# Inputs and result laid out by partition on the host, without transposes of context and weights on the chip

**Trace summary.** One profiled execution on the slowest core, in us unless ns is written; L12 is line 12 of the kernel. 1 busy time (PEld: TensorE's weight loads), 2 busy tenths in 40 slices (PEclk: granted clock), 3 DMA queues, 4 the chain that ended last, 5 costly groups with the idle time before them and its releaser, 6 DMA issues.

```text
span 494.2 us, 11017 instructions
## 1 busy us (share of the span) xinstructions
PE 453.3 (92%) x3724; PEld 341.0 (69%) x3724; DVE 358.1 (72%) x930; ACT 287.7 (58%) x559; POOL 319.0 (65%) x525
## 2 busy tenths in 40 slices
PE   6859888999999999999999999899989997899996
PEld 5646555676677777677767877686858775687674
DVE  4657877899988878968656747775766756877864
ACT  2424566766787774565674476536664477446452
POOL 7895889898868676546934584547635573446553
PEclk9988999999999999999999999999999999999999
DMA  6340000040101000020000000000000000000000
GB/s 164 79 140 2 0 3 3 1 119 5 56 3 57 1 1 0 1 55 0 2 1 0 2 1 1 0 0 0 0 0 1 2 1 0 23 1 23 0 23 21
DMA packets 19353, 9.80 MB, mean 20 GB/s; under 512 B 6535, under 2 KB 18792, under 8 KB 19304
## 3 DMA queue, kind: packets, MB, share of 16 engines
q1 hardware_dynamic: 18584, 9.04, 6.9%
q10 hardware_dynamic: 720, 0.13, 0.2%
HBM read 8.12 MB, written 1.05 MB: 19 GB/s over the span
## 4 chain that ended last, share of the span: by engine, by line
PE 49%; POOL 18%; DVE 14%; issue 13%; ACT 4%; POOLq 1%; ACTq 0%; DVEq 0%
PE PS L1774 9%; PE PS L1776 9%; PE PS L1775 8%; POOL HLO L618 3%; DVE work L1382 2%; PE PS L1700 2%; PE PS L1694 2%; PE PS L1930 2%; DVE work L1387 2%; PE PS L1689 2%; PE PS L1662 2%; PE PS L1734 2%; POOL rs L437 1%; DVE RDT L1135 1%; PE PS L1677 1%
## 5 line engine op out<-in xcount | busy, mean ns | idle before, releaser
L618 POOL TENSOR_TENSOR HLO<-work,HHI 128x512 fp32r<-128x512 f32 x111 | 143.1, 1292 | 128.2 <-ACT HHI L869 124.8
L876 ACT ACTIVATE work<-PS 128x512 f32<-128x512 f32 x112 | 66.8, 596 | 91.1 <-PE PS L1776 88.4
L1382 DVE TENSOR_TENSOR work<-work,PS 128x512 f32<-128x512 f32 x104 | 71.0, 683 | 57.3 <-ACT work L876 32.3
L1387 DVE TENSOR_TENSOR work<-PS,work 128x512 f32<-128x512 f32 x112 | 77.2, 691 | 19.2 <-POOL HLO L618 10.8
L869 ACT ACTIVATE HHI<-work 128x512 fp32r<-128x512 f32 x111 | 69.8, 629 | 29.3 <-DVE work L1387 29.1
L1099 DVE TENSOR_REDUCE nmax<-PS 128x4 f32<-128x512 f32 x64 | 42.2, 683 | 8.3 <-PE PS L1662 7.9
L738 ACT ACTIVATE EX<-PS 128x512 f32<-128x512 f32 x64 | 35.0, 603 | 12.3 <-PE PS L1677 12.1
L1774 PE MATMUL PS<-HHI,W0H_down 128*128 128x512 f32 x72 | 35.0, 485 | 0.2
L1774 PE MATMUL PS<-H2H,W0H_gate 128*128 128x512 f32 (+1 forms) x72 | 32.0, 444 | 0.7 <-ACT work L876 0.7
L1930 PE MATMUL PS<-CWT,sel 128*128 128x512 bf16 (+1 forms) x68 | 26.5, 390 | 6.5 <-DVE work L1382 6.0
L1774 PE MATMUL PS<-H2H,W0H_up 128*128 128x512 f32 (+1 forms) x72 | 29.2, 406 | 2.9 <-DVE work L1387 2.9
(11 more groups left out here) (355 smaller groups left out, 1204.3 us busy)
## 6 DMA issues: line engine op xcount, KB each, us to landing
X<-in_x_dram SPq DMA_DIRECT2D x4, 256.0 KB, 5.2
raw<-in_L_ffn_e_gate_dram SPq DMA_DIRECT2D x1, 1024.0 KB, 5.5
raw<-in_L_ffn_e_up_dram SPq DMA_DIRECT2D x1, 1024.0 KB, 7.2
out_dram<-X SPq DMA_DIRECT2D x3, 256.0 KB, 2.3
raw<-in_L_ffn_We_gate_dram SPq DMA_DIRECT2D x1, 512.0 KB, 4.0
raw<-in_L_ffn_We_up_dram SPq DMA_DIRECT2D x1, 512.0 KB, 3.9
raw<-in_L_ffn_We_down_dram SPq DMA_DIRECT2D x1, 512.0 KB, 4.1
ctx_nat<-in_ctx_dram SPq DMA_DIRECT2D x1, 462.0 KB
```

What stands on the lines that cost most here:

```text
L618: pool.tensor_tensor(HLO[t][:], HH[k % 2][:], HHI[t][:].bitcast(F32), ALU.subtract).then_inc(m_sem["lo"], 1)
L876: act.activation(SG[c % 2][:], PS[:, c % 2, :], ACT.Silu).then_inc(S["silu"], 1)
L1382: dve.tensor_tensor(SG[c % 2][:], SG[c % 2][:], PS[:, 4, :], ALU.mult).then_inc(S["scaled"], 1)
L1387: dve.tensor_tensor(HH[c % 2][:], PS[:, 2 + c % 2, :], SG[c % 2][:], ALU.mult).then_inc(S["hid"], 1)
```

**Timings so far.**

| what | value |
|---|---|
| median of 3 runs | 496.0 us (495.77 to 497.8) |
| span of the profiled execution | 494.2 us |
| TensorE (PE) busy | 453.3 us, 92% |
| VectorE (DVE) busy | 358.1 us, 72% |
| GpSimd (POOL) busy | 319.0 us, 65% |
| ScalarE (ACT) busy | 287.7 us, 58% |
| DMA packets | 19353, of which 18792 under 2 KB |
| the chain that ended last | PE 49%, POOL 18%, DVE 14%, issue 13% |

**Computes.**

```
x = x + tanh(g_xattn[0]) * L0_xattn(layernorm(x), ctx, ctx, Wq, bq, Wk, bk, Wv, bv, Wo, bo)
    # Q = q @ Wq.T + bq; K = k @ Wk.T + bk; V = v @ Wv.T + bv; 16 heads, each sees every 16th of 77 rows; @ Wo.T + bo
x = x + tanh(g_ffn[0]) * L0_ffn(layernorm(x), ...)
    # rmsnorm, self-attention with 16 heads, rmsnorm, router, best 2 of 8 experts (256 wide) and a shared one
x = x + tanh(g_xattn[1]) * L1_xattn(layernorm(x), ctx, ...)
    # similarities of tokens and context, hq_hat = A @ ctx, features @ W_qv
x = x + tanh(g_ffn[1]) * L1_ffn(layernorm(x), ...)
    # router @ Wg.T, best 2 of 16 experts (64 wide): (silu(x @ We_gate.T) * (x @ We_up.T)) @ We_down.T, and a shared one
```

**Modification.** The host brings every input into the order in which it lies on the chip (partition first), and turns context, cross-attention weights, second router and second mixture's weights. Each tensor becomes one or two transfers; eight columns of parameters become one. The context comes twice: turned, and (after the tokens) as it was. The result leaves with the partition first and the host reorders it. The second mixture's weights are copied by ScalarE and subtracted by VectorE straight from `raw`; the transfer of its last part now waits for the third subtraction instead of the third turn.

```diff
-    TURN_AT = [(0, 4), (0, 14), (0, 15), (0, 16), (0, 17), (1, 0), (1, 1), (1, 2), (1, 3), (1, 5)]
+    TURN_AT = [(0, 4), (0, 14), (0, 15), (0, 16), (0, 17), (1, 0), (1, 1), (1, 2), (1, 3)]
...
-                sp.dma_start(X[:, g * GB:(g + 1) * GB, :], a["x"][g * GB:(g + 1) * GB].rearrange("b s d -> s b d")).then_inc(x_in[g], 16)
+                sp.dma_start(X[:, g * GB:(g + 1) * GB, :], a["x"][:, g * GB:(g + 1) * GB, :]).then_inc(x_in[g], 16)
...
-                sp.dma_start(ctx_nat[:, at, :], a["ctx_1024"][at].rearrange("b s d -> s b d")).then_inc(ctx_in[k], 16)
-            for i, n in enumerate(("Wk", "Wv")):
-                sp.dma_start(w_nat[:, i, :], a["L0_xattn_" + n]).then_inc(wkv_in, 16)
+                sp.dma_start(ctx_t[:, at, :], a["ctx_turned"][:, at, :]).then_inc(ctx_in[k], 16)
+            sp.dma_start(w_nat[:, 0:2, :], a["cross_weights"][:, 0:2, :]).then_inc(wkv_in, 16)
...
+            sp.dma_start(ctx_nat[:], a["ctx_1024"]).then_inc(nat_in, 16)
...
-                    sp.wait_ge(turn_ps, 3)
+                    sp.wait_ge(turn_lo, 3)
+                sp.dma_start(r[:, 0:NC1 + 2, :], a["second_" + n]).then_inc(raw_in[3 + k], 16)
...
             def turn(t):
                 def go():
-                    act.wait_ge(turn_ps, t + 1)
...
-                        act.activation(W1H[t // 3][:, c0:c1, :], PS[:, turn_bank(t), 0:(c1 - c0) * P].rearrange("p (c f) -> p c f", f=P),
-                                       ACT.Copy).then_inc(turn_hi, 1)
+                    if t % 3 == 0:
+                        act.wait_ge(raw_in[3 + t // 3], 16)
+                    c0, c1 = TURNS[t % 3]
+                    act.activation(W1H[t // 3][:, c0:c1, :], raw[(t // 3 + 1) % 2][:, c0:c1, :], ACT.Copy).then_inc(turn_hi, 1)
...
-                    dve.tensor_tensor(W1L[t // 3][:, c0:c1, :], PS[:, turn_bank(t), 0:(c1 - c0) * P].rearrange("p (c f) -> p c f", f=P),
+                    dve.tensor_tensor(W1L[t // 3][:, c0:c1, :], raw[(t // 3 + 1) % 2][:, c0:c1, :],
                                       W1H[t // 3][:, c0:c1, :].bitcast(F32), ALU.subtract).then_inc(turn_lo, 1)
...
-            def turn_context(k):
-                pe.wait_ge(ctx_in[min(k, 1)], 16)
-                for j in range(4):
-                    ins = pe.transpose(PS[:, 1 + k, j * TC:(j + 1) * TC], ctx_nat[:, 4 * k + j, :], identf[0:TC, 0:TC])
-                ins.then_inc(pre_ps, 1)
-            def turn_output_weights():
...
-            keep_going(3, PS[:, 7, 0:P])
-            turn_context(0)
...
-            def turn(t):
-                def go():
...
-                    for c in range(c0, c1):
-                        ins = pe.transpose(PS[:, bank, (c - c0) * P:(c - c0 + 1) * P], raw[(t // 3 + 1) % 2][:, c, :], identf[:])
-                    ins.then_inc(turn_ps, 1)
...
-    out = nc.dram_tensor("out_0_dram", (B, P, D), _mybir.dt.float32, kind="ExternalOutput").ap()
+    out = nc.dram_tensor("out_0_dram", (P, B, D), _mybir.dt.float32, kind="ExternalOutput").ap()
```

More of the change, by code:

```diff
@@ L41, with heads_of @@
 SELECT_AT = (3, 6, 9)
+NC0 = E0 * F0 // P
+NC1 = E1 * F1 // P
+def heads_of(j):
+    return range(8 * (j // 2) + j % 2, 8 * (j // 2) + 8, 2)
 def build(nc, a, out):
-    NC0 = E0 * F0 // P
-    NC1 = E1 * F1 // P
     TURNS = [(0, 4), (4, 8), (8, 10)]
-    TURN_AT = [(0, 4), (0, 14), (0, 15), (0, 16), (0, 17), (1, 0), (1, 1), (1, 2), (1, 3), (1, 5)]
+    TURN_AT = [(0, 4), (0, 14), (0, 15), (0, 16), (0, 17), (1, 0), (1, 1), (1, 2), (1, 3)]
     RB = ((4, 5, 7, 5), (5, 5, 5, 5))
@@ L76, in build @@
         tg = sb("tg", [P, 4])
-        bq_c, bk_c, bv_c, n1w, n2w, w1_c, w2s, w3s = (
-            sb(n, [P, 1]) for n in ("bq_c", "bk_c", "bv_c", "n1w", "n2w", "w1_c", "w2s", "w3s"))
+        columns = sb("columns", [P, 8])
+        bq_c, bk_c, bv_c, n1w, n2w, w1_c, w2s, w3s = (columns[:, k:k + 1] for k in range(8))
         bo_r = sb("bo_r", [P, D])
@@ L84, in build @@
         wr0 = sb("wr0", [P, E0])
-        wr1_nat = sb("wr1_nat", [E1 + 1, D])
         wr1 = sb("wr1", [P, E1 + 1])
@@ L133, in build @@
             QS = [sbe(f"QS{u}", [P, H, SLOT], BF16) for u in range(NQS - 1)]
-            w_t = sbe("w_t", [P, 3, D])
+            w_t = w_nat[:, 0:3, :]
+            short_lived = sbe("short_lived", [P, 3, D])
             BQ = sbe("BQ", [P, P])
@@ L204, in build @@
         x_in = [sem(f"x_in{g}") for g in range(G)]
-        ctx_in = [sem(f"ctx_in{k}") for k in range(2)]
+        ctx_in, nat_in = [sem(f"ctx_in{k}") for k in range(2)], sem("nat_in")
         raw_in = [sem(f"raw_in{k}") for k in range(6)]
         halved = sem("halved")
-        turn_ps, turn_hi, turn_lo = sem("turn_ps"), sem("turn_hi"), sem("turn_lo")
+        turn_hi, turn_lo = sem("turn_hi"), sem("turn_lo")
         consts, pool_c, dve_c = sem("consts"), sem("pool_c"), sem("dve_c")
-        tg_ready, pre_ps, pre_sb = sem("tg_ready"), sem("pre_ps"), sem("pre_sb")
+        tg_ready = sem("tg_ready")
         out_done = sem("out_done")
@@ L238, in first_of_expert @@
             return c % MOE[m]["per"] == 0 if c < MOE[m]["n"] else (m == 1 and c == MOE[m]["n"])
-        def turn_bank(t):
-            return (7, 5)[TURN_AT[t][0]]
         def mixtures(eng, chunks, first_steps, second_steps, matching):
@@ L266, in side, with turns @@
             return g % 2 if m == 0 else 0
-        def turns(g, turn, n=10):
-            return [(c, turn(t)) for t, (of, c) in enumerate(TURN_AT[:n]) if of == g]
+        def turns(g, turn):
+            return [(c, turn(t)) for t, (of, c) in enumerate(TURN_AT) if of == g]
         def routed(p):
@@ L284, in by_chunk @@
             return made
-        def heads_of(j):
-            return range(8 * (j // 2) + j % 2, 8 * (j // 2) + 8, 2)
         def batches(slot_of, first, last):
@@ L322, in _ @@
             sp.dma_start(bo_r[:], row(a["L0_xattn_bo"], P)).then_inc(gates_in, 16)
[L323 to L326, removed]
+            smalls = [(bsim_c[:], row(a["L1_xattn_b_sim"], P)), (bqv_r[:], row(a["L1_xattn_b_qv"], P))]
             for to, what in smalls:
                 sp.dma_start(to, what).then_inc(small_in, 16)
[L329 to L338, removed]
+            sp.dma_start(wqkv[:], a["self_weights"][:, 0:3 * D]).then_inc(wb_in, 16)
+            sp.dma_start(wo[:], a["self_weights"][:, 3 * D:4 * D]).then_inc(wb_in, 16)
             sp.dma_start(wr0[:], a["L0_ffn_router_w"]).then_inc(wr_in, 16)
@@ L344, in _ @@
                     sp.wait_ge(halved, 1)
[L345 to L354, removed]
+                sp.dma_start(r[:], a["first_" + n]).then_inc(raw_in[k], 16)
+            sp.dma_start(wr1[:], a["second_router"]).then_inc(wr_in, 16)
+            sp.dma_start(wqv[:], a["matching_weights"]).then_inc(wqv_in, 16)
             for k, n in enumerate(KINDS):
@@ L359, in _ @@
                 else:
-                    sp.wait_ge(turn_ps, 3)
[L361 to L367, removed]
+                    sp.wait_ge(turn_lo, 3)
+                sp.dma_start(r[:, 0:NC1 + 2, :], a["second_" + n]).then_inc(raw_in[3 + k], 16)
             for g in range(G - 1):
                 sp.wait_ge(m_sem["x"], G + g + 2)
-                sp.dma_start(out[g * GB:(g + 1) * GB].rearrange("b s d -> s b d"), X[:, g * GB:(g + 1) * GB, :]).then_inc(out_done, 16)
+                sp.dma_start(out[:, g * GB:(g + 1) * GB, :], X[:, g * GB:(g + 1) * GB, :]).then_inc(out_done, 16)
             for k in range(2):
@@ L374, in _ @@
                 at = slice(B - GB + 2 * k, B - GB + 2 * k + 2)
-                sp.dma_start(out[at].rearrange("b s d -> s b d"), X[:, at, :]).then_inc(out_done, 16)
+                sp.dma_start(out[:, at, :], X[:, at, :]).then_inc(out_done, 16)
             sp.wait_ge(out_done, 16 * (G + 1))
@@ L459, in bias_group @@
                 pool.tensor_tensor(Xg, Xg, tgbo[:].unsqueeze(1).broadcast_to([P, GB, D]), ALU.add).then_inc(a_sem["bias"], 1)
-            pool.wait_ge(bias_in, 16 * 3)
-            pool.tensor_copy(BQ[:], bq_c[:].broadcast_to([P, P])).then_inc(a_sem["bq"], 1)
+            pool.wait_ge(bias_in, 16)
+            pool.tensor_copy(BQ[:], bq_c.broadcast_to([P, P])).then_inc(a_sem["bq"], 1)
             for u in range(NKS):
@@ L534, in halves_of_weights @@
                     if c == 0:
-                        pool.wait_ge(raw_in[k], 32)
+                        pool.wait_ge(raw_in[k], 16)
                     step(pool.tensor_copy(W0H[k][:, at, :], raw[k % 2][:, at, :]))
@@ L647, in context @@
                 def context(j):
+                    pool.wait_ge(nat_in, 16)
                     pool.wait_ge(c_sem["hq"], g + 1)
@@ L665, in _ @@
         def _(act):
[L667 to L670, removed]
+            act.dma_start(columns[:], a["columns"]).then_inc(bias_in, 16)
+            act.dma_start(w_nat[:, 2:4, :], a["cross_weights"][:, 2:4, :]).then_inc(wa_in, 16)
             for s in at_one["act"]:
                 act.sem_inc(s, 1)
[L675 to L685, removed]
             def folded_keys(g):
@@ L711, in _ @@
```

(110 more changed lines are left out.)

4 lines of the change are left out of this document (removed).

**After the run.** The kernel needs nearly the same time, 0.35% less.

The changed kernel took 494.61 us (median of 10 runs, 494.02 to 495.39) against 496.0 us: a ratio of 0.9965, 95% interval 0.9954 to 0.9976. It is faster by 0.35%, which the prediction counted as "within 0.5%".

What follows compares the result with a forecast made beforehand. The prediction took GpSimd's chain to bound the start and TensorE most of the middle, with VectorE fuller from 194 to 213 us. Sum: 496.0 - 0.2 - 3.1 - 0.1 = 492.6 us, range 490.0 to 495.3.

Steps and rivals of the forecast that it cites:

- within 0.5%: Whole kernel: the case that the time changes by no more than 0.5% either way, chance 0.31.
- 3.1 us in the middle: 178 to 228 us: net gain from taking the second mixture's weight and router turns out of TensorE's stream, about 3.1 us.
- 0.2 us at the start: To about 36 us: wider packets bring x sooner, but GpSimd's chain keeps all its steps; gain 0.2 us.
- 0.1 us at the end: End of the kernel: the last result transfer has wider packets and may save 0.1 us.
- the most likely case, faster by over 0.5%: Whole kernel: the changed kernel is faster by more than 0.5%, chance 0.64.
- 3.4 us of turns: Middle, TensorE's stream: 30 turns of 0.11 us each, 3.3 us, and 0.1 us for the router.
- 0.7 us of a wait: Middle: one wait of 0.7 us, of the turns for VectorE, goes too.
- 1 us where VectorE is the fuller engine: 194 to 213 us: VectorE keeps its subtractions, removed turns only become waits for it; 1 us taken off the gain.
- the failed step: Start, to about 36 us: context turns run beside GpSimd's chain, so removing them changes nothing there; x sooner gives 0.2 us.
- the known dip at 35 to 40 us: Start: granted clock 0.50 there after TensorE idled about 3 us; the dip was expected to stay, counted as 0.
- The strongest way to slower: Before 36 us: TensorE, idler, stays at half clock another 5 us or more; with the middle's gain eaten, 498.5 us.

**Why the prediction was right in the middle and wrong at the start.**

The prediction was 492.6 us, 3.4 us faster, made of 3.1 us in the middle, 0.2 us at the start and 0.1 us at the end. It measured 494.61 us, 1.4 us faster by the medians and 1.7 us by the spans. The time lies in the range (490.0 to 495.3), but the most likely case, faster by over 0.5%, did not come.

**Main cause, shown.** Taking the 30 turns of the second mixture's weights and the router's out of TensorE's stream wins 3.24 us (from 1.61 us behind at the first chunk of the first mixture to 1.63 us ahead behind the turns); that part alone, put into the kernel before, won 3.25 us in the same chunks and ran at a ratio of 0.9926. About half of it was lost at the start, where the first self-attention sequence began 1.79 us later (37.73 instead of 35.94 us), since TensorE, without its turns, ran at half clock from about 12.4 to 15.9 us and x landed 1.0 us later. With x in its old layout, fillers in TensorE's gap and a late context transfer, it began at 35.87 us and the whole gain was kept: 3.20 us at the last output copy, ratio 0.9918.

**The middle: right, 3.1 us forecast, 3.24 measured.** The terms were 3.4 us of turns and 0.7 us of a wait, less 1 us where VectorE is the fuller engine; the 1 us came out at 0.9 (4.1 - 3.24). Between 196 and 207 us, where VectorE was full, nothing was won, as forecast. One thing was missed that could have spoilt it: VectorE's subtractions got 3.3 us longer in sum (8.7 instead of 5.4 us). No loss shows from it. A likely reason, not tried by itself, is that they no longer stand behind TensorE's turns: TensorE's 0.7 us wait for a subtraction is gone.

**The start: the failed step is that the turns of the context run beside GpSimd's chain, so that taking them away costs nothing, and that x comes 0.2 us sooner.** The 0.2 us to be won was 1.8 us lost. Two things replace it.

First, those turns kept TensorE at work, mostly by pushing its next products and fillers back: with them gone these ended at 8.55 instead of 10.83 us, while the product after them came 0.85 us later. TensorE idled 3.59 us instead of 0.44, was busy 0.55 instead of 3.56 of 4 us (8 to 12 us), and the next 4 us were granted 0.57 instead of 1.00. The prediction had looked for that only at the known dip at 35 to 40 us. TensorE's keys and values of group 1 then came late, VectorE did the statistics behind them late, and GpSimd, which before never waited for them, began its second scales at 19.10 instead of 17.44 us. The half clock put 0.80 us between GpSimd's first and second scales (5.74 instead of 4.94 us); with nothing but fillers added to the changed kernel it was 4.89 us.

Second, x did not land sooner with wider packets but 1.0 us later (7.17 instead of 6.14 us), and the first scales came 0.86 us later. With x in its old layout beside everything else of the change it landed at 5.63 us.

The two lie side by side and can't be priced one by one. With x early and the half clock left, the first self-attention sequence began at 37.13 us, 0.60 us earlier: VectorE, sooner ready, waited the longer for TensorE. With the clock held from 12 to 16 us and x late (7.66 us) it began at 37.41 us, 0.32 us earlier. With both mended it began at 35.87 us, 1.86 us earlier, and the loss of 1.79 us was gone.

**Why x landed later is half open.** With the transfers behind it held back until it had landed, x in wide packets came at 5.56 us; in narrow packets with the others running, at 5.63 us. So in these traces it takes both, wide packets of x and company on the DMA engines. Each landing is read from one execution, and three kernels with wide packets and company spread over 0.5 us (7.17, 7.3 and 7.66 us). Which transfer it is was not tried.

**The strongest way to slower** named the right mechanism, TensorE idler and so longer at half clock, but expected it as an extension of the dip at 35 us. That one stayed and only moved with the chain (0.63 from 35 to 40 us); the new one lay 20 us earlier. Its sum also slips: 498.5 us is 496.0 plus 2.5 us once, where the text says twice.

**The end: 0.1 us forecast, 0.0 measured.** From the last output copy to the end of the span both kernels took 4.2 us.

**What to carry to other kernels.**

Before work is taken off an engine because it is off the chain, ask whether the engine's clock lives on it: here turns beside the chain kept TensorE's gap at 0.44 us, where it became 3.59 us without them, and the products for the keys and values behind the gap feed the chain two engines further on. Work taken off in front of a gap widens it, as what stands behind the work moves forward. Look for such a gap over the whole stage, not only where the profile already shows a dip. Slack of the chain's owner is to be measured too: GpSimd's next scales started just as VectorE's last statistics of before were ready (16.98 + 0.38 = 17.36, 17.44 us), and when these statistics were ready 1.66 us later (19.02 us), the scales began 1.66 us later (19.10 us). Where two inputs of one step both come late, mending one shows little: 0.32 or 0.60 us here, and 1.86 us for both.

**What the hardware showed that was not expected.**

- VectorE's subtraction of 128x512 took 0.68 or 0.69 us with one operand in PSUM, and 0.72 to 1.74 us with both in SBUF. Each of those six in the changed kernel began while GpSimd's subtraction of the same shape (both operands in SBUF) ran, and each ended 0.55 us after GpSimd's had ended, however early it had begun; one of 128x256 with no work of GpSimd beside it took 0.41 us, as with PSUM (0.42). GpSimd's own stayed at 1.29 us; but where GpSimd came second, its copy of 77x256 took 0.86 instead of 0.41 us. So in these rows the second to start waits for the first. The Trainium skill, page "GPSIMD Engine Reference", section "Specifications", has GpSimd's SBUF interfaces shared with VectorE, with contention for VectorE instructions "with two SBUF inputs"; the trace agrees, with up to 1.05 us for one subtraction (1.74 against 0.69). One of the six pairs:

```profile
216.13 1.29 POOL L592 TENSOR_TENSOR HLO<-work,HHI 128x512 fp32r<-128x512 f32 x1 [1.16 <-ACT HHI L827]
216.61 1.36 DVE L1376 TENSOR_TENSOR W1L_up<-raw,W1H_up 128x512 fp32r<-128x512 f32 x1 [0.35 <-ACT W1H_up L851]
```

- The same 15 fillers held the clock in one kernel's trace (1.00 from 12 to 16 us, 1.80 us busy in the 4 us ahead) and not in another's (0.57, with 2.28 us busy). How busy the stretch ahead was does not alone say what is granted.
- The profile's clock column can read 1.00 where TensorE ran at the lower level: a pair of products took 1.06 us under it, and the same pair 0.60 us later in the same kernel.
- With fewer, larger packets in all (4456 in the changed kernel instead of 19353) the first transfer needed landed later, 7.17 instead of 6.14 us.
